# Attention values mixed two head groups at a time, contexts loaded into the space of their high parts, a weight turned on VectorE and a shorter FP6 rounding in a fused perceiver block

## The edit

- Mixing: up to quarter 27 the products of two quarters with their values stand behind one another, after every second quarter; the exponentials have three buffers instead of two, and ScalarE waits for the mix of three quarters back.
- Contexts: `raw`, until now a tile of its own, has two buffers that share their memory with the two buffers of `ctxT_hi` (the contexts' high parts). A unit's load is issued at slot 4, two units ahead, and waits for the last projection of the unit whose high parts lie there; the turns stand in slots 10 and 12 in pairs, the high parts (which wait for all four turns) in 13 and 14, the low parts in 14 and 16.
- Weight: the feed-forward weight is loaded in blocks and, once rounded, turned by four VectorE transposes in slots 67 to 71. The 16 TensorE transposes and the four copies out of PSUM are gone.
- FP6 rounding: 11 steps instead of 13, for the weight and for the rows of both batches.
- Tail: the causal mask is added by an fp32r product instead of a float32 one, the bias of the self projection by GpSimd instead of a TensorE product; the order of products on TensorE, of outputs on ScalarE and of steps on VectorE is changed, and one filler product is gone.

```diff
-NEG = -3.0e38
+NEG = -2.0 ** 126
...
-ROUND = 1.5 * 2.0 ** 20
+
+ROUND = 1.25 * 2.0 ** 20
+NEXT = 1.0 + 2.0 ** -23
 PLANES = 3
+
+EX = 3
+PAIRED = 28
...
             plan[slot_of(u, 2, 2)] = ("V", 2, u + 1)
             plan[slot_of(u, 3, 0)] = ("K", 1, u + 1)
             plan[slot_of(u, 3, 2)] = ("V", 3, u + 1)
-    for r, g in enumerate((19, 35, 51, 67)):
-        plan[g] = ("W", r, None)
 
     for t, g in enumerate((114, 116, 118, 120)):
         plan[g] = ("Y", t, UNITS - 1)
...
 PLAN = plan_pieces()
 
 
-TURN = {slot_of(u, 0, 6 + 2 * c): (c, u + 2) for u in range(UNITS - 2) for c in range(C)}
-LOW_BEHIND = 2
+RELOAD, TURN, HIGH, LOW = 4, {10: (0, 1), 12: (2, 3)}, {13: (0, 1), 14: (2, 3)}, {14: (0, 1), 16: (2, 3)}
+LAST_TURN = SLOTS * (UNITS - 2)
+
+
+def chunks_at(table, g):
+    return [(c, g2 // SLOTS + 2) for g2 in (g // SLOTS * SLOTS, g // SLOTS * SLOTS - SLOTS)
+            if 0 <= g2 < LAST_TURN for c in table.get(g - g2, ())]
+
+
 PROLOGUE = ([("T", c, 0) for c in range(C)] + [("K", m, 0) for m in range(C)]
             + [("V", t, 0) for t in range(3)])
 ORDER = PROLOGUE + [PLAN[g] for g in sorted(PLAN)]
...
 K_ORDER = [p for p in ORDER if p[0] == "K"]
...
 
-QUANT_STEPS = 13
-QUANT_SLOTS = [g for g in range(3, ALL_SLOTS) if g % 8 != 5][:QUANT_STEPS * C]
+QUANT_STEPS = 11
+QUANT_SLOTS = [g for g in range(3, ALL_SLOTS) if g % SLOTS < 10 or g % SLOTS == 15][:QUANT_STEPS * C]
+
+WEIGHT_TURN = (67, 68, 69, 71)
 QUANT_AT = {g: divmod(n, QUANT_STEPS) for n, g in enumerate(QUANT_SLOTS)}
 
...
         def sem(name):
             return cx.enter_context(nc.semaphore(name))
 
-        raw = sb("raw", [P, UT, E])
+
+        with ExitStack() as until_turned:
+            raw = until_turned.enter_context(nc.sbuf_tensor("raw", [P, 2, UT, E], F32))
         ctxT_hi = sb("ctxT_hi", [P, 2, C, UK], F32R)
         with ExitStack() as until_split:
             ctx_turned = until_split.enter_context(nc.sbuf_tensor("ctx_turned", [P, 2, C, UK], F32))
...
         k_lo = sb("k_lo", [P, UK], F32R)
         v = sb("v", [P, 2, UT, E])
         vn = sb("vn", [P, 2, UT, HG * D])
-        ex = sb("ex", [P, 2, UT, HG, TQ])
+        ex = sb("ex", [P, EX, UT, HG, TQ])
 
         xt = sb("xt", [P, B, E])
         xn = sb("xn", [P, B, E])
...
         over_wkv = sb("over_wkv", [P, 3, C, E])
 
         ex_f = ex[:].rearrange("p n t j q -> p (n t j q)")
-        wkv_raw = ex_f.rearrange("p (c n) -> p c n", c=C)
+        wkv_raw = ex_f[:, 0:2 * C * E].rearrange("p (c n) -> p c n", c=C)
         wq = v[:, 1]
         xnT = vn[:].rearrange("p n t e -> p (n t e)").rearrange("p (c b q) -> p c b q", c=C, b=B)
         qs = outT
 
...
 
 
         ctx_blocks = ctx_in.rearrange("b (n d j) (i r) -> n b i d j r", n=UNITS_PER_B, d=D, i=HG)
-        blocks_raw = raw[:].rearrange("p t (q r) -> p (t q) r", r=P)
-        natural_raw = raw[:].rearrange("p t (m k) -> p t k m", k=C)
-        chunk_raw = raw[:].rearrange("p t (q a k) -> p k (t q) a", k=C, a=D)
+        blocks_raw = [raw[:, par].rearrange("p t (q r) -> p (t q) r", r=P) for par in range(2)]
+        natural_raw = raw[:, 1].rearrange("p t (m k) -> p t k m", k=C)
+        chunk_raw = [raw[:, par].rearrange("p t (q a k) -> p k (t q) a", k=C, a=D) for par in range(2)]
+
+
+        fW_blocks = fW.rearrange("(d j) (i r) -> i j d r", j=D, i=HG)
+        weight_blocks = fw[:].rearrange("p t (q r) -> p (t q) r", r=P)
+        weight_chunk = fw[:].rearrange("p t (q a k) -> p k (t q) a", k=C, a=D)
+        rows_chunk = [xn[:, b].rearrange("p (m k) -> p k m", k=C) for b in range(B)]
 
         def turned_at(c, u):
             return C * (u - 1) + c + 1
...
 
         @block.sync
         def _(sp):
+            def last_use(u):
+                return max(NUM["K", C - 1, u], NUM["V", UT - 1, u]) + 1
+
             def reload_raw(u):
                 if u == 1:
                     sp.wait_ge(piece, NUM["T", C - 1, 0] + 1)
                 else:
-                    sp.wait_ge(turned, turned_at(C - 1, u - 1))
+                    sp.wait_ge(piece, last_use(u - 2))
                 for i in range(HG):
-                    sp.dma_start(blocks_raw[head_rows(i)], ctx_blocks[u % UNITS_PER_B, u // UNITS_PER_B, i]
+                    sp.dma_start(blocks_raw[u % 2][head_rows(i)], ctx_blocks[u % UNITS_PER_B, u // UNITS_PER_B, i]
                                  ).then_inc(ctx_loaded, 16)
 
             def load_wkv(n, cols):
...
             sp.wait_ge(zeroed, B)
             sp.wait_ge(q_hi_out, 1)
             move_queries(0, q_hi_places[4:], q_hi[:, 0])
-            reload_raw(2)
             sp.wait_ge(cols_ready, 2)
-            sp.dma_start(fw[:], weight(fW)).then_inc(fw_loaded, 16)
+            for i in range(HG):
+                sp.dma_start(weight_blocks[head_rows(i)], fW_blocks[i]).then_inc(fw_loaded, 16)
             sp.wait_ge(done["bias_added"], B)
             sp.dma_start(bias_rows[:, 1], abo.partition_broadcast(P)).then_inc(abo_loaded, 16)
             for g in range(ALL_SLOTS):
+                if g % SLOTS == RELOAD:
+                    u = g // SLOTS
+                    if u + 2 < UNITS:
+                        reload_raw(u + 2)
+                    elif u + 2 == UNITS:
+                        sp.wait_ge(piece, last_use(u))
+                        sp.dma_start(wo_sb[1], weight(xWo)).then_inc(w_loaded["o", 1], 16)
                 if g in PLAN and PLAN[g][0] == "K":
                     move_keys(*PLAN[g][1:])
-                if g in TURN:
-                    c, u = TURN[g]
-                    if c == C - 1 and u + 1 < UNITS:
-                        reload_raw(u + 1)
-                    if c == C - 1 and u + 1 == UNITS:
-                        sp.wait_ge(turned, turned_at(c, u))
...
                 if NORMALISE in slots:
                     norm_bias(0)
                 if LQK in slots:
-                    pool.wait_ge(drained, W_DRAINED)
+                    pool.wait_ge(done["w_turned"], C)
                     attn_ready(0)
             pool.wait_ge(mixed, B + QUARTERS - 1)
             attn_ready(1)
             norm_power(1)
             ffn_power(0)
+            pool.wait_ge(done["rows_kept"], 1)
+            add_bias(1, 1)
             ffn_power(1)
 
         @block.scalar
...
             def exps(g):
                 q, t = divmod(g, UT)
                 act.wait_ge(maxed, g + 1)
-                if t == 0 and q >= 2:
-                    act.wait_ge(mixed, B + q - 1)
+                if t == 0 and q >= EX:
+                    act.wait_ge(mixed, B + q - EX + 1)
                 for j in range(HG):
-                    ins = nc.scalar.activation(ex[:, q % 2, t, j], score[t][:, j * TQ:(j + 1) * TQ], ACT.Exp,
+                    ins = nc.scalar.activation(ex[:, q % EX, t, j], score[t][:, j * TQ:(j + 1) * TQ], ACT.Exp,
                                                bias=negmax[:, t, j:j + 1], accum_out=sums[:, q % 2, t, j:j + 1])
                 ins.then_inc(exped, 1)
 
...
                     split_K(*PLAN[g][1:])
-                if g in TURN:
-                    split_turned(*TURN[g])
+                for c, u in chunks_at(HIGH, g):
+                    split_turned(c, u)
                 if g == NORM_T_OUT:
                     norm_T_out(0)
                 if g == LQK_OUT:
...
                 if g == GLOB_OUT:
                     glob_out(0)
 
+            act.wait_ge(consts, 8)
+            nc.scalar.activation(mask_ops[:, 0], ident[:], ACT.Copy).then_inc(done["mask_ops"], 1)
+            nc.scalar.activation(mask_ops[:, 1], causal[:], ACT.Copy).then_inc(done["mask_ops"], 1)
             norm_T_out(1)
             act.wait_ge(done["norm_T_half"], 1)
             nc.scalar.activation(flat3(normT[:, 1, C // 2:]), late_bank[:, E // 2:], ACT.Copy).then_inc(done["norm_T_late"], 1)
...
             dots_exp(1)
             lv_out(1)
             gq_T_out(1)
+            glob_out(1)
             dots_T_out(1)
             loc_out(1)
-            glob_out(1)
             quant_T_out(0)
             quant_T_out(1)
 
...
                     nc.tensor.matmul(bank[:, cols], ctxT_hi[:, par, c, k], wkv_lo[:, c, w], start=False, stop=False)
                     ins = nc.tensor.matmul(bank[:, cols], ctxT_lo[:, par, c, k], wkv_hi[:, c, w],
                                            start=False, stop=c == C - 1)
-                ins.then_inc(piece, 1)
-
-            def weight_rows(r):
-                pe.wait_ge(done["w_quant"], r + 1)
-                bank = bank_of["W", r, None]
-                for c in range(C):
-                    ins = nc.tensor.transpose(bank[:, c * P:(c + 1) * P], fw[:, r, c * P:(c + 1) * P], ident[:])
...
                 b, m = q // (C * UNITS_PER_B), q % C
                 for j in range(HG):
                     ins = nc.tensor.matmul(att[b][D * j:D * j + D, m * TQ:(m + 1) * TQ],
-                                           vn[:, q % 2, t, j * D:(j + 1) * D], ex[:, q % 2, t, j],
```

(109 more changed lines are left out.)

6 lines of the change are left out of this document (removed).

## What the kernel has to compute

```python
x = x + _L0_xattn_ref(_layernorm(x, axis=-1), ctx_1024, ...)   # 128 queries, 2048 keys per batch, 16 heads of 32
x = x + _L0_attn_ref(_layernorm(x, axis=-1), ...)              # 4 local causal heads, 12 linear-attention heads
x = x + _L0_ffn_ref(_layernorm(x, axis=-1), ...)               # both operands rounded to an FP6 grid

# cross attention
kv = (encoded_features @ Wkv + bkv).reshape(b, tk, 2, H, D).transpose(2, 0, 3, 1, 4)
scores = jnp.einsum('bhqd,bhkd->bhqk', q, k) / math.sqrt(D)
attn = jax.nn.softmax(scores, axis=2)          # over the queries, for each key
out = jnp.einsum('bhqk,bhkd->bhqd', attn, v)

# FP6 rounding, blocks of 32
scales = jnp.maximum(jnp.max(jnp.abs(blocks), axis=-1) / FP6_E2M3_MAX, eps)
q = _nearest_on_grid(blocks / scales[..., None], _GRID)
out = xd @ wd.T + bias
```

## Baseline

| | before |
|---|---|
| median of 3 runs (lowest to highest) | 353.25 us (352.16 to 353.30) |
| profiled execution, its own time | 351.75 us |
| its span in the trace | 350.0 us |
| PE (TensorE matmul) busy | 338.5 us, 97% |
| PEld (weight load) busy | 269.3 us, 77% |
| DVE (VectorE) busy | 260.4 us, 74% |
| ACT (ScalarE) busy | 250.5 us, 72% |
| POOL (GpSimd) busy | 48.9 us, 14% |
| stretch 70 to 110 us: PE, DVE, ACT busy | 40.00, 34.86, 33.50 us of 40 |
| stretch 330 to 340 us: PE, DVE, ACT busy | 9.09, 9.45, 0.60 us of 10 |
| granted TensorE clock, all stretches | 1.00 (2.4 GHz) |
| chain that ended last | PE 84%, DVE 7%, ACT 6%, issue 2% |

### Profiler output for the unedited kernel

The page is one execution under the profiler, slowest core; times in us unless marked ns, Lnnn a source line. Parts: engine busy times, 40 slices in busy tenths (PEclk is TensorE's granted clock), DMA queues, the critical chain, the costliest instruction groups (busy, mean ns, idle before and its releaser), DMA issues.

```text
span 350.0 us, 7487 instructions
## 1 busy us (share of the span) xinstructions
PE 338.5 (97%) x2603; PEld 269.3 (77%) x2603; DVE 260.4 (74%) x464; ACT 250.5 (72%) x1162; POOL 48.9 (14%) x60
## 2 busy tenths in 40 slices
PE   7989999999999999999999989999999999979986
PEld 7878788888888888888886778688888888545455
DVE  2898879977997899689756964488655655556894
ACT  3456498887888888877887687678898998934200
POOL 8002011111113102111111130111111111100000
DMA  8997902395259643963496639382634344910001
GB/s 268 285 280 181 251 30 62 97 216 139 70 127 200 143 97 95 224 196 91 123 196 200 207 99 205 85 273 71 202 93 111 101 115 107 322 63 3 0 0 60
DMA packets 41702, 49.78 MB, mean 142 GB/s; under 512 B 5048, under 2 KB 22720, under 8 KB 41536
## 3 DMA queue, kind: packets, MB, share of 16 engines
q1 hardware_dynamic: 41648, 49.30, 54.8%
q10 hardware_dynamic: 16, 0.00, 0.0%
HBM read 23.60 MB, written 0.52 MB: 69 GB/s over the span
## 4 chain that ended last, share of the span: by engine, by line
PE 84%; DVE 7%; ACT 6%; issue 2%; POOL 0%; POOLq 0%; DVEq 0%
PE score L822 13%; PE att L829 8%; PE proj L746 7%; PE proj L745 7%; PE proj L744 7%; PE proj L754 7%; PE proj L756 7%; PE proj L755 7%; ACT ex L678 3%; PE score L796 2%; PE score L769 2%; PE att L769 1%; DVE negmax L1378 1%; PE score L1004 1%; PE att L851 1%
## 5 line engine op out<-in xcount | busy, mean ns | idle before, releaser
L678 ACT ACTIVATE ex<-score,negmax 128x128 f32<-128x128 f32 x512 | 181.3, 387 | 42.5 <-DVE negmax L1378 42.1
L678 ACT ACTIVATION_READ_ACCUMULATOR ex<-score,negmax 128x1 f32 x512 | 115.7, 226 | 0.0
L1378 DVE TENSOR_REDUCE negmax<-score 128x4 f32<-128x512 f32 x128 | 86.5, 682 | 35.8 <-PE score L822 35.8
L482 POOL TENSOR_TENSOR vn<-v,rsums 128x512 f32<-128x512 f32 x31 | 33.6, 1083 | 227.1 <-DVE rsums L1388 227.1
L754 PE MATMUL proj<-wkv_hi,ctxT_hi 128*128 128x512 f32 (+1 forms) x144 | 53.5, 371 | 0.0
L756 PE MATMUL proj<-wkv_hi,ctxT_lo 128*128 128x512 f32 (+1 forms) x144 | 53.2, 369 | 0.0
L755 PE MATMUL proj<-wkv_lo,ctxT_hi 128*128 128x512 f32 (+1 forms) x144 | 53.1, 369 | 0.0
L746 PE MATMUL proj<-ctxT_hi,wkv_lo 128*128 128x512 f32 x120 | 47.5, 396 | 0.0
L745 PE MATMUL proj<-ctxT_lo,wkv_hi 128*128 128x512 f32 x120 | 47.5, 396 | 0.0
L744 PE MATMUL proj<-ctxT_hi,wkv_hi 128*128 128x512 f32 x120 | 47.4, 395 | 0.0
L822 PE MATMUL score<-q1S,kS 128*128 128x256 f32 x192 | 36.2, 307 | 0.0
(11 more groups left out here) (263 smaller groups left out, 435.0 us busy)
## 6 DMA issues: line engine op xcount, KB each, us to landing
kS<-k_hi SPq DMA_DIRECT2D x120, 64.0 KB, 2.1
kS<-k_hi SPq DMA_DIRECT2D x60, 128.0 KB, 2.4
kS<-k_lo SPq DMA_DIRECT2D x58, 128.0 KB, 2.3
raw<-in_ctx SPq DMA_DIRECT2D x28, 256.0 KB, 5.1
raw<-in_ctx SPq DMA_DIRECT2D x1, 1024.0 KB, 5.0
ex<-in_L_xattn_Wkv SPq DMA_DIRECT2D x2, 512.0 KB, 7.0
v<-in_L_xattn_Wq SPq DMA_DIRECT2D x1, 1024.0 KB, 10.2
ex<-in_L_xattn_Wkv SPq DMA_DIRECT2D x1, 1024.0 KB, 9.6
```

The costliest lines, as they stand in the source:

```text
L482: nc.gpsimd.tensor_tensor(vn[:, q % 2].rearrange("p t (j d) -> p t j d", j=HG), v[:, u % 2, :, m * P:(m + 1) * P].rearrange("p t (j d) -> ...
L678: ins = nc.scalar.activation(ex[:, q % 2, t, j], score[t][:, j * TQ:(j + 1) * TQ], ACT.Exp, bias=negmax[:, t, j:j + 1], accum_out=sums[:, ...
L1378: nc.vector.tensor_reduce(negmax[:, t], score[t][:].rearrange("p (j q) -> p j q", j=HG), AX.X, ALU.max, negate=True).then_inc(maxed, 1)
```

## Timing with the edit

New time over old: 1.0231, so slower.

The changed kernel takes 360.65 us (median of 4 runs, 359.59 to 362.43) against 352.71 us for the kernel before (4 runs): a ratio of 1.0231, 95% interval 1.018 to 1.0282. It is slower by about 8 us; 345.8 us were forecast, in a range from 342.5 to 350.0.

The account below looks back on a forecast made before the run. It took TensorE's instructions to bound the slots, and a chain through VectorE's rounding and TensorE the tail. Savings of 4.2 + 2.0 + 2.2 = 8.4 us, less 0.9 us for waits, gave 345.8 us, range 342.5 to 350.0.

Parts of the forecast that it names:

- terms for TensorE's own work: On TensorE between the slots: fourteen paired mixes save 4.2 us, and the weight's transposes leaving it save 2.0 us.
- the tail: After the slots: values' sums fill VectorE's wait, 0.8 us, and batch 0 loses two rounding steps, 1.4 us; together 2.2 us.
- a matter of 0.9 us: In each unit: waits from bunched turns and splits of the contexts, low parts ready at slot 16, wanted at 18; 0.9 us off.
- the premise that between the slots TensorE's work is the time: From 70 to 190 us TensorE is busy without a gap, so in the slots its instructions set the time.
- 15% to spare: From 70 to 190 us VectorE and ScalarE have about 15% spare; VectorE, losing rounding steps and copies, does not become the bound.
- its strongest rival: Bunched splits delay the values' projection 1.5 us or more in six units, mixes save 0.1 us each: about 355 us; slower 0.06.
- Fourteen changes of tile shape: On TensorE around the mixes: each of fourteen pairs saves one change of 0.3 us, 4.2 us.
- the weight's transposes: They leave TensorE, four times 0.5 us, 2.0 us; VectorE takes four turns of 1.06 us instead.
- the two rounding steps saved in batch 1: In the tail: they bring nothing, as TensorE's chain of product 3.43 us and filler 4.32 us now ends last.
- what sets batch 0 after the change: In the tail, a chain through VectorE's rounding and TensorE: batch 0 loses two rounding steps of 0.7 us, 1.4 us.

## Review

### Why the prediction was wrong

The prediction was 345.8 us (342.5 to 350.0), faster with a chance of 0.90; measured were 360.65 us, 2.3% slower than before. Its terms for TensorE's own work and for the tail were about right. It failed in the step that took the context part (loads, turns and splits of the contexts) for a matter of 0.9 us, and with it in the premise that between the slots TensorE's work is the time.

**The main cause.** The context part costs 15.3 us: without pairs the kernel takes 361.65 us with it and 346.39 us without it. The larger share comes from the context loads. Since their tile shares memory with the high parts, they can start only when the unit's last key projection has read these, in slot 4, which is just when that projection's keys are to be copied, and they must be there for the turns in slot 10. With the loads of six units taken out, so that their turns read other data and the result is not the reference's, the changed kernel falls by 10.7 us, to 349.99 us. The mechanism stands in the trace of the changed kernel: the four loads take 2.7 us of issue in front of the key copies, the last copy lands 3.54 us after its issue (median before 2.3 us), and VectorE, which needs that copy's buffer, stands still for 2.76 us. What follows it in VectorE's order comes later, and TensorE waits 2.49 us for low parts at the border of the unit. Without the loads the wait at this border is 1.24 us. Moving the conflict does not end it: with the loads in a queue of their own the kernel takes 361.79 us, as the last copy then lands 5.3 to 7.2 us after its issue; with the loads behind the copies it takes 364.05 us, as VectorE then waits 3.16 us for the loads. The smaller share is the slots themselves: with turns and splits in the late slots, but a context tile and a load as before, the kernel takes 351.09 us, 4.7 us more than with the early slots of the kernel before. The two belong together: with early slots and the loads at slot 12, VectorE waits for the copies' buffer for 9.7 us in all, longer than the 8.7 us of the full change, and TensorE still has no gap from 70 to 190 us. There a wait is at most 2.1 us long, against 3.3 us, and the low parts are made earlier. That the moved loads would cost as much with early turns was not tried.

**The step that failed.** The prediction saw that the contexts' low parts would be ready only at slot 16 and wanted at 18, and took off 0.9 us in all for it. It judged VectorE by the sum of its work (15% to spare, fewer rounding steps) and not by its order. VectorE does have less work in the changed kernel, 254.6 us busy instead of 260.4, and is nevertheless what TensorE waits for. The moved loads did not enter the sum at all: the text named their wait neither as a cost nor in its strongest rival. That rival, splits that hold up the values' projection by 1.5 us or more in each of six units, had the right place and the right sign, with 355 us, but not the size: the late slots alone cost 4.7 us. With the loads on top TensorE waited up to 2.49 us at a border, and a slowed clock behind two of these waits was added; the time was 360.65 us.

**The clock.** Part of the loss is paid after the waits. The granted clock of the changed kernel is 1.00 up to the wait that ends at 143.4 us. It falls within that wait, while TensorE is idle: the mean is 1.00 from 142.5 to 143.0 us, 0.75 from 143.0 to 143.4 us, and 0.50 behind it, the lower of its two levels, 1.2 GHz. The products behind the wait start 0.43 instead of 0.23 us apart until about 146.6 us, and the mean of the stretch from 144 to 148 us is 0.67 of full speed. The timeline of TensorE and that stretch:

```profile
143.44 0.77 PE L782 MATMUL proj<-wkv_hi,ctxT_hi 128*128 128x512 f32 x1 [2.49 <-DVE ctxT_lo L1183]
144.01 0.63 PE L783 MATMUL proj<-wkv_lo,ctxT_hi 128*128 128x512 f32 x1
...
148.20 1.96 PE L850 MATMUL att<-ex,vn 128*32 128x128 f32 x64
...
181.46 0.77 PE L782 MATMUL proj<-wkv_hi,ctxT_hi 128*128 128x512 f32 x1 [2.48 <-DVE ctxT_lo L1183]
...
187.49 1.97 PE L850 MATMUL att<-ex,vn 128*32 128x128 f32 x64
```

```profile
144.00:148.00 4.00, 4.00 (x15) 3.18 (x13) 3.19 (x7) 3.43 (x19) 0.91 (x1) 0.67 0.28 70
```

At the border at 181.5 us the clock falls earlier in the wait (mean 0.74 from 180.5 to 181.0 us), and all twelve products run at the lower level: 5.25 us (181.46 to 186.71) instead of the 2.87 us of the border at 107.5 us (107.50 to 110.37). At the borders at 71.5 and 107.5 us nothing falls, though the second of these waits was as long. From the wait's end to the mix behind it, it is 3.31 us at 107.5 us, 4.76 us at 143.4 us and 6.03 us at 181.5 us, so the slow clock costs 1.45 and 2.72 us, 4.2 us in all, and these products lie on the chain that ended last. The profiled executions with and without the loads are 10.0 us apart (spans of 358.3 and 348.3 us). By these lines about 4.2 us of that are the clock, 3.6 us the waits for low parts (8.8 and 5.2 us in total) and 2.5 us TensorE's waits for the buffer `k_lo`; 1.3 us go the other way, in a wait for values that only the kernel without loads has. That sum of 9.0 us is an estimate for one execution: in the four of the changed kernel the mean clock lay between 0.986 and 0.991, in those without loads between 0.999 and 1.000.

**Pairs.** Fourteen changes of tile shape saved at 0.3 us each, 4.2 us, were forecast. TensorE does save them: two mixes side by side hold it for 1.88 us, two single ones for 2.02 us, and the three score products on either side of a mix, which take 0.45 and 0.46 us instead of 0.35 us, stand there once instead of twice. That is 0.35 us for each pair, a little more than forecast. The Trainium skill, "TensorEngine Tiling (Array Packing)", section Key Properties, says that changing the tiling mode drains TensorE; these starts agree with that, with about 0.1 us at each change (0.45 and 0.46 us against 0.35 us). But the kernel gains nothing that stands clear of the noise: 361.65 us without and 360.65 us with pairs in the full change, 349.89 us without and 349.99 us with pairs when the loads are out. What TensorE gains between two unit borders it waits at the next one: there 1.24 us with pairs and 0.45 us without. The step that missed is that TensorE's work is the time; that held before the change and ended with it. What pairs give where the contexts are early was not tried.

**Weight and rounding between the slots.** 2.0 us were forecast for the weight's transposes. With the weight, rounding and tail parts alone, the time from the first scores to the last fell from 265.3 to 262.3 us, 3.0 us, and the kernel from 352.55 to 346.39 us. Which of the parts gave the third microsecond was not taken apart.

**Tail.** 2.2 us were forecast, and 2.4 measured (46.0 to 43.6 us with these parts alone, 43.7 in the full change). That the two rounding steps saved in batch 1 bring nothing, because a filler product on TensorE ends later, was right: VectorE is done at 349.8 us, the filler lets the transposes start at 351.1 us. Wrong in detail was what sets batch 0 after the change: its rounded rows are ready at 340.7 us, but TensorE is still in the self projection and transposes them at 341.1 us.

### What to carry to other kernels

When a change lets two tiles share memory, write down the window that this leaves for the transfer, from the last reader of the old contents to the first reader of the new, and lay every other transfer in that window beside it; here the load and the key copies both had to fit between slots 4 and 10. For an engine whose instructions follow one another in program order, spare time in the sum says little: follow its instructions through the stretch where its result is wanted, since one wait there moves all that stands behind it. Work saved on the engine that was the bound is worth its time only while that engine is still the bound, so price the parts of a change that move other engines first.

### What the runs showed of the hardware

- Here a transfer in a queue of its own did not keep out of the way of another. With the context loads issued by GpSimd, the key copies were issued without delay by SyncE, and the last of them landed 5.64, 5.34 and 7.18 us after its issue in three units, against 3.54, 3.47 and 4.09 us when the loads stood in SyncE's own queue ahead of it. The Trainium skill, "DMA: Bandwidth & Descriptors", section Issuing engines are not separate DMA queues, says that transfers run on the same 16 DMA engines whichever engine starts them, and that several issuers save only issue time; this run agrees.
- Three idle times of TensorE of nearly the same length (2.49, 2.49 and 2.48 us, ending at 107.5, 143.4 and 181.5 us of one execution) had different ends: after the first the products went on 0.23 us apart, after the second seven of them and after the third all twelve ran mostly 0.43 us apart. A wait of a given length has no fixed price in clock here.
